# Column hat grids by one DMA transfer an image, two product buffers, and another order of the stages

## The diff under test

The column hats are no longer split, widened on TensorE and copied by ScalarE. One transfer an image reads the image's 28 rows of `angle`, each of them four times, straight into one of two `colhat` buffers of a whole image; the order of the 16 cells in the widened rows and of the taps is changed to suit. `whole` has two buffers. Tiles are merged or moved to make room (`lstd` and `lrec` into `lvar`, `ste` into an area used again later). Numbers in the tables of stages change in most places, so stages stand in another order on all engines.

```diff
@@ -146,14 +146,12 @@
                     f[2 * len(units) * REACH * PH + x, u, :, :, (c_of < x) | (c_of >= x + REACH)] = OUTSIDE
     padded[..., :WIN] = f.reshape(P, len(KS), BH, WIN)
     c["c_factor"] = padded.reshape(P, -1)
-    g = np.zeros((2, M4, len(KS), REACH, M4, len(KS), REACH, PH), np.float16)
+    g = np.zeros((M4, len(KS), REACH, M4, len(KS), PH, REACH), np.float16)
     for n4 in range(M4):
         for k in range(len(KS)):
-            at = TAP_ORDER.index(KS[k])
             for j in range(REACH):
-                g[0, n4, k, j, n4, at, j, :] = 1
-                g[1, n4, k, j, n4, at, :, j] = 1
-    c["c_widen"] = g.reshape(2, M4 * len(KS) * REACH, M4, WHOLE).transpose(1, 0, 2, 3).reshape(M4 * len(KS) * REACH, -1)
+                g[n4, k, j, n4, k, :, j] = 1
+    c["c_widen"] = g.reshape(M4 * len(KS) * REACH, -1)
     sel = np.zeros((2, M4, E1, E1 // M4, M4, C, M4), np.float16)
     for m in range(M4):
...
@@ -223,31 +221,32 @@
 BEAT = 18
 
 
-START_STAGES = (("pairsum", 1, 1, range(SH)), ("xsplit", 5, 1, (0, 1)), ("krow", 9, 9, range(1, YL)), ("kernel", 13, 1, range(SH, 2 * SH)),
-                ("pairsum", 21, 1, range(SH, 2 * SH)), ("kernel", 25, 1, range(2 * SH, 3 * SH)),
-                ("weights", 45, 1, (0,)), ("clear", 48, 1, (0,)), ("clear", 64, 1, (1,)))
-NORM_STAGES = (("mean0", 1.5, 1), ("centre0", 2, 1), ("square0", 3.5, 1), ("sum0", 4.5, 1), ("root0", 6, 1), ("scale0", 7, 1),
-               ("norm0", 10.5, 2), ("xsplit", 12, 2))
-
-
-FIRST_STAGES = (("mean1", 2, 1), ("centre1", 2, 1), ("square1", 3, 1), ("sum1", 3.5, 1), ("root1", 5, 1), ("scale1", 6, 1),
-                ("norm1", 8, 2), ("logits", 9, 2), ("max", 10, 1), ("exp", 11, 1), ("keep0", 12, 1), ("keep1", 12.5, 1),
-                ("keep2", 14, 1), ("keep3", 14.5, 1), ("keep4", 16, 1), ("gates_t", 17, 2), ("pooled", 19, 1),
-                ("hidden", 20, 1), ("hidden_t", 21.5, 1), ("experts", 23, 1), ("expert_t", 24, 1), ("mix", 25.5, 2),
-                ("mean2", 26.5, 1),
-                ("centre2", 27, 1), ("square2", 28, 1), ("sum2", 29.5, 1), ("root2", 30, 1), ("scale2", 30.5, 1))
-PLACE_STAGES = (("high2", 32.5, 1), ("low2", 33, 1), ("norm2", 34.5, 2), ("affine", 36, 4), ("sine", 37.5, 1), ("offsets", 38.5, 1), ("places", 40, 4),
-                ("split", 43.5, 1))
-PLACES_LATER = 12
-GRID_AT = 44.5
-
-LAST_STAGES = (("deform_t", 0, 2), ("mean3", 3, 1), ("centre3", 4, 1), ("square3", 5, 1), ("sum3", 6, 1), ("root3", 7, 1),
-               ("scale3", 8, 1), ("norm3", 11, 1), ("router", 13, 1), ("shift", 13, 1), ("rexp", 15, 1),
-               ("top0", 16, 9), ("top1", 17, 9),
-               ("top2", 18, 9), ("top3", 20, 9), ("top4", 21, 9), ("top5", 22, 9), ("top6", 23, 9), ("top7", 24, 9),
-               ("top8", 25, 9),
+START_STAGES = (("pairsum", 0, 1, range(SH)), ("xsplit", 5, 1, (0, 1)), ("krow", 8, 9, range(1, YL)), ("kernel", 12, 1, range(SH, 2 * SH)),
+                ("pairsum", 21, 1, range(SH, 2 * SH)), ("kernel", 24, 1, range(2 * SH, 3 * SH)),
+                ("weights", 45, 1, (0,)), ("clear", 47, 1, (0,)), ("clear", 61, 1, (1,)))
+NORM_STAGES = (("mean0", 1.5, 1), ("centre0", 2, 1), ("square0", 3.5, 1), ("sum0", 4.5, 1), ("root0", 6, 1), ("scale0", 6, 1),
+               ("norm0", 11, 2), ("xsplit", 12, 2))
+
+
+FIRST_STAGES = (("mean1", 2, 1), ("centre1", 2, 1), ("square1", 3.5, 1), ("sum1", 3.5, 1), ("root1", 6, 1), ("scale1", 6, 1),
+                ("norm1", 8, 2), ("logits", 9.5, 2), ("max", 11, 1), ("exp", 11.5, 1), ("keep0", 12.5, 1), ("keep1", 12.5, 1),
+                ("keep2", 14, 1), ("keep3", 15, 1), ("keep4", 17, 1), ("gates_t", 17.5, 2), ("pooled", 19.5, 1),
+                ("hidden", 20.5, 1), ("hidden_t", 21.5, 1), ("experts", 22.5, 1), ("expert_t", 23.5, 1), ("mix", 24.5, 2),
+                ("mean2", 26, 1),
+                ("centre2", 27, 1), ("square2", 27.5, 1), ("sum2", 27.5, 1), ("root2", 29, 1), ("scale2", 29.5, 1))
+PLACE_STAGES = (("high2", 32, 1), ("low2", 33, 1), ("norm2", 34.5, 2), ("affine", 36, 4), ("sine", 37.5, 1), ("offsets", 38.5, 1), ("places", 39.5, 4),
+                ("split", 43, 1))
+COLUMNS_AHEAD = 1
+PLACES_LATER = 14
+GRID_AT = 45
+
+LAST_STAGES = (("deform_t", 0, 2), ("mean3", 3, 1), ("centre3", 3, 1), ("square3", 5, 1), ("sum3", 5, 1), ("root3", 7, 1),
+               ("scale3", 8, 1), ("norm3", 12, 1), ("router", 13, 1), ("shift", 13, 1), ("rexp", 15, 1),
+               ("top0", 16, 9), ("top1", 16, 9),
+               ("top2", 19, 9), ("top3", 19, 9), ("top4", 19, 9), ("top5", 22, 9), ("top6", 23, 9), ("top7", 24, 9),
+               ("top8", 24, 9),
                ("top_t", 27, 9))
-COPIES_AT = (14, 14), (14, 14)
+COPIES_AT = (17, 17), (15, 14)
 SPREAD_AT = (27, 45)
 LOWER_ROWS = YB + 4
...
@@ -277,8 +276,10 @@
         late = PLACES_LATER if b == BLK - 1 else 0
         for i in range(2 * M4):
             g = 2 * M4 * b + i
-            at += [(beside(s + GRID_AT + late + i), "colhat", g), (beside(s + GRID_AT + late + i + 0.5), "rowhat", g)]
-            if i % 2:
+            at.append((beside(s + GRID_AT + late + i + 0.5), "rowhat", g))
+            if i % 2 == 0:
+                at.append((beside(s + GRID_AT + late + i - COLUMNS_AHEAD), "columns", g // 2))
+            else:
                 at.append((beside(s + GRID_AT + late + i + 1), "whole", g // 2))
                 at.append((beside(s + GRID_AT + late + i + 1), "rows", g // 2))
...
@@ -379,12 +380,11 @@
         dconv_hi = sb(ctx, "dconv_hi", [P, TAPS, 2 * C], F16)
         dconv_lo = sb(ctx, "dconv_lo", [P, TAPS, 2 * C], F16)
         factor = sb(ctx, "factor", [P, len(KS), BH, P], F16)
-        ste = sb(ctx, "ste", [P, 4, 96])
         ste_hi = sb(ctx, "ste_hi", [P, 4, 96], F16)
         ste_lo = sb(ctx, "ste_lo", [P, 4, 96], F16)
         QP = M4 * len(KS) * REACH
         disp = sb(ctx, "disp", [96 + PH, 2, QP])
-        widen = sb(ctx, "widen", [QP, 2, M4, WHOLE], F16)
+        widen = sb(ctx, "widen", [QP, M4, WHOLE], F16)
         bn = sb(ctx, "bn", [P, 6, 2])
         router = sb(ctx, "router", [P, M4 * E1])
...
@@ -401,9 +401,9 @@
         info = sb(ctx, "info", [96 + PH, PIX])
         angle = sb(ctx, "angle", [QP, PIX])
         hat = sb(ctx, "hat", [QP, PIX])
-        part = [sb(ctx, f"part{i}", [QP, PIX], F16) for i in range(4)]
-        colhat = sb(ctx, "colhat", [WHOLE, CHUNK])
-        whole = sb(ctx, "whole", [WHOLE, PIX])
+        part = [sb(ctx, f"part{i}", [QP, PIX], F16) for i in range(2)]
+        colhat = sb(ctx, "colhat", [WHOLE, 2, PIX])
+        whole = sb(ctx, "whole", [WHOLE, 2, PIX])
         whole_hi = sb(ctx, "whole_hi", [WHOLE, 2, PIX], F16)
...
@@ -597,6 +600,15 @@
                     sp.dma_start(rows_dve[b % 2][part * half:(part + 1) * half, n4], src[0:half, w % 2]).then_inc(rows_in[w % 2], 16)
                     sp.dma_start(rows_act[b % 2][part * q:(part + 1) * q, n4], src[half:WHOLE, w % 2]).then_inc(rows_in[w % 2], 16)
 
+            def columns(w):
+
+                b, n4 = divmod(w, M4)
+                sp.wait_ge(hat_ready, 4 * b + 4)
+                if w >= 2:
+                    sp.wait_ge(whole_ready, 2 * (w - 1))
+                sp.dma_start(colhat[:, w % 2], angle[n4 * QP // M4:(n4 + 1) * QP // M4, None].broadcast_to(
+                    [QP // M4, REACH, PIX])).then_inc(columns_in[w % 2], 16)
+
             def channel_copies(r):
 
...
@@ -645,16 +657,15 @@
 
                 if b:
                     pool.wait_ge(filled, NUMBER["rowhat", 2 * M4 * b - 1] + 1)
-                for i, src in enumerate((hat, angle)):
-                    pool.wait_ge(high_ready, 2 * b + i + 1)
-                    nc.gpsimd.tensor_tensor(part[2 * i + 1][:], src[:], part[2 * i][:], ALU.subtract).then_inc(rest_ready, 1)
+                pool.wait_ge(high_ready, b + 1)
+                nc.gpsimd.tensor_tensor(part[1][:], hat[:], part[0][:], ALU.subtract).then_inc(rest_ready, 1)
 
             def whole_rests(w):
 
                 if w >= 2:
                     pool.wait_ge(rows_in[w % 2], 64 * (w // 2))
                 pool.wait_ge(wholehi_ready, w + 1)
-                nc.gpsimd.tensor_tensor(whole_lo[:, w % 2], whole[:], whole_hi[:, w % 2], ALU.subtract).then_inc(wholelo_ready, 1)
+                nc.gpsimd.tensor_tensor(whole_lo[:, w % 2], whole[:, w % 2], whole_hi[:, w % 2], ALU.subtract).then_inc(wholelo_ready, 1)
 
             def strips(h):
...
@@ -953,10 +965,11 @@
                 fl, n = fill_of("rowhat", g)
                 w, j = divmod(g, 2)
                 dve.wait_ge(filled, n)
-                dve.wait_ge(colhat_ready, g + 1)
-                if w and j == 0:
-                    dve.wait_ge(wholelo_ready, w)
-                nc.vector.tensor_tensor(whole[:, j * CHUNK:(j + 1) * CHUNK], fl[0:WHOLE, 0:CHUNK], colhat[:], ALU.mult).then_inc(whole_ready, 1)
+                if j == 0:
+                    dve.wait_ge(columns_in[w % 2], 16 * (w // 2 + 1))
+                    if w >= 2:
```

(63 more changed lines are left out.)

## The program it belongs to

```python
y = yy[None, None, :, None] + dy[None, :, None, None] + off_y
x = xx[None, None, None, :] + dx[None, :, None, None] + off_x
y0 = jnp.floor(y); x0 = jnp.floor(x)
wy = y - y0;       wx = x - x0
...
return v00 * ((1 - wy) * (1 - wx))[None] + v01 * ((1 - wy) * wx)[None] \
     + v10 * (wy * (1 - wx))[None] + v11 * (wy * wx)[None]
...
out = jnp.einsum('nckhw,ock->nohw', samp, dconv_w.reshape(O, C, 9))
```

## The kernel as it stood

| | us |
|---|---|
| median of 3 runs (532.72 to 539.27) | 534.4 |
| the profiled execution | 532.01 |
| its span in the trace | 530.2 |
| TensorE busy (share of the span) | 451.2 (85%) |
| VectorE busy | 342.9 (65%) |
| ScalarE busy | 283.4 (53%) |
| GpSimd busy | 124.9 (24%) |
| share of the chain that ended last: TensorE, VectorE, GpSimd, ScalarE | 55%, 21%, 8%, 8% |

### Profiler output for the unedited kernel

The page is one execution under the profiler, slowest core; times in us unless marked ns, Lnnn a source line. Parts: engine busy times, 40 slices in busy tenths (PEclk is TensorE's granted clock), DMA queues, the critical chain, the costliest instruction groups (busy, mean ns, idle before and its releaser), DMA issues.

```text
span 530.2 us, 18088 instructions
## 1 busy us (share of the span) xinstructions
PE 451.2 (85%) x7872; PEld 332.4 (63%) x7872; DVE 342.9 (65%) x659; ACT 283.4 (53%) x488; POOL 124.9 (24%) x123
## 2 busy tenths in 40 slices
PE   0389979998899688988898798999987999899767
PEld 0367647755566476856777576767765787767432
DVE  5978834462435455574337778847699486996783
ACT  5233352356757659686765695455753336443411
POOL 1373260114134200354024512005422021000100
PEclk9999989997999799997999897999998899999766
DMA  8200100000002200022001151000260001400230
GB/s 227 68 1 0 48 9 1 1 1 0 1 1 54 56 9 2 3 56 56 2 2 44 42 129 39 4 18 2 71 159 23 2 19 28 115 2 19 62 78 31
DMA packets 13144, 19.70 MB, mean 37 GB/s; under 512 B 2669, under 2 KB 12033, under 8 KB 13033
## 3 DMA queue, kind: packets, MB, share of 16 engines
q1 hardware_dynamic: 13066, 18.54, 13.5%
HBM read 4.89 MB, written 1.61 MB: 12 GB/s over the span
## 4 chain that ended last, share of the span: by engine, by line
PE 55%; DVE 21%; POOL 8%; ACT 8%; issue 6%; DMA 1%; SPq 0%; DVEq 0%; ACTq 0%; POOLq 0%
PE bank L1441 10%; PE bank L1596 6%; PE bank L1642 6%; PE bank L1617 5%; POOL whole_lo L657 3%; DVE sw L968 3%; PE bank L1705 2%; PE bank L1563 2%; PE bank L1554 2%; PE bank L1688 2%; PE bank L1576 2%; PE bank L1530 2%; DVE gx L1061 2%; PE bank L1487 2%; POOL cur L668 1%
## 5 line engine op out<-in xcount | busy, mean ns | idle before, releaser
L968 DVE TENSOR_TENSOR sw<-bank,small 119x448 f32<-119x448 f32 x112 | 69.2, 618 | 39.3 <-PE bank L1596 38.3
L1617 PE MATMUL bank<-dconv_hi,cur 128*128 128x64 f16 (+1 forms) x784 | 68.6, 199 | 0.0
L1617 PE MATMUL bank<-dconv_lo,cur 128*128 128x64 f16 (+1 forms) x784 | 66.9, 199 | 0.9 <-issue 0.8
L1642 PE MATMUL bank<-sw,zw 119*32 119x56 f32 x3136 | 63.2, 221 | 0.0
L1617 PEld LDWEIGHTS bank<-dconv_hi,cur 128*128 128x128 f16 x784 | 58.8, 100 | 0.3 <-issue 0.2
L1297 ACT ACTIVATE sw<-bank 119x448 f32<-119x448 f32 x84 | 45.9, 546 | 23.1 <-PE bank L1596 23.1
L1304 ACT ACTIVATE zw<-bank 119x512 f32<-119x512 f32 x56 | 33.2, 593 | 44.7 <-PE bank L1617 44.5
L1617 PEld LDWEIGHTS bank<-dconv_lo,cur 128*128 128x128 f16 x784 | 56.3, 100 | 1.1 <-issue 1.1
L1596 PE MATMUL bank<-rows_dve,factor 128*128 128x112 f16 x448 | 43.0, 220 | 15.5 <-DVE sw L968 15.2
L1642 PEld LDWEIGHTS bank<-sw,zw 119*32 119x32 f32 x3136 | 46.8, 112 | 10.9 <-issue 5.6
L1596 PEld LDWEIGHTS bank<-rows_dve,factor 128*128 128x128 f16 x448 | 28.1, 100 | 28.9 <-DVE sw L968 20.1
(11 more groups left out here) (195 smaller groups left out, 987.3 us busy)
## 6 DMA issues: line engine op xcount, KB each, us to landing
xc<-mc SPq DMA_DIRECT2D x32, 196.0 KB, 3.8
tok<-in_x SPq DMA_DIRECT2D x4, 392.0 KB
rows_dve<-whole_hi SPq DMA_DIRECT2D x16, 98.0 KB, 2.1
rows_dve<-whole_lo SPq DMA_DIRECT2D x16, 98.0 KB, 2.2
out<-yout SPq DMA_DIRECT2D x8, 196.0 KB, 1.9
rows_act<-whole_hi SPq DMA_DIRECT2D x16, 73.5 KB, 2.2
rows_act<-whole_lo SPq DMA_DIRECT2D x16, 73.5 KB, 2.3
factor<-in_c_factor SPq DMA_DIRECT2D x1, 896.0 KB
```

What stands on the lines that cost most here:

```text
L968: nc.vector.tensor_tensor(sw[st % 2][:, u].rearrange("p t n a x -> p (t n a) x"), bank[n % 2][0:WIN, 0:size].rearrange("p (k x) -> p k x", ...
L1617: ins = mm(to[:, :, pair * 2 * C:(pair + 1) * 2 * C], src, w[:, k:k + n], start=kk % ZSPLIT == 0 and pair == 0 and w is dconv_hi, stop=kk ...
L1642: ins = mm(to[n4 * C:(n4 + 1) * C], zw[:, v % 2, kk, n4 * C:(n4 + 1) * C], sw[st % 2][:, ks, :, n4, step_place(v)], start=False, stop=kk = ...
```

## Timing with the edit

New time over old: 0.9677, so faster.

| kernel | median us | runs | ratio to the kernel before, 95% interval |
|---|---|---|---|
| before | 535.75 | 4 | 1 |
| after | 517.17 (512.59 to 518.4) | 4 | 0.9677 [0.9628, 0.9727] |

The change makes the kernel 3.2% faster. The profiled execution of after took 512.59 us, its span is 510.8 us.

What follows compares the result with a forecast made beforehand. The prediction took TensorE as nearly always busy in the sampling grids, interrupted by a loop over VectorE, ScalarE and GpSimd. It summed 534.4 - 8 - 4 - 2 = 520.4 us and predicted 520 us, range 509 to 530.

Steps and rivals of the forecast that it cites:

- The new order of the stages: Changed stage tables on all engines: could not be priced, so 0 us was put on it.
- 32 x 0.33 = 10.6 us, I count 8: Sampling grids, L1576: 64 of 128 widening matmuls removed, 0.33 us a pair on the chain; 8 us counted.
- I count 4: Second product buffer takes away VectorE's 15.9 us wait for the low half; TensorE has other work in much of it.
- 2 in all: One of two subtractions ahead of a block's grids goes: 1.6 us a block, partly refilled by the new transfer.
- it should land about when it is wanted: 16 added column transfers of 351 KB, 4 to 6 us each, start about one image ahead, images 6.0 us apart.
- the loop over the engines: In the grids: product on VectorE, high half on ScalarE, low half on GpSimd, only then the next product; interrupts TensorE.
- ScalarE's relief: 32 evacuations removed, which stood 14.7 us waiting for the single column buffer; ScalarE rarely the limit, so nothing counted.

Runs made afterwards that it cites:

- early and place tables only: Kernel before with the new stage numbers of first convolution, norms, gates, experts, hats and grids; last experts and channel copies as before: 526.07 us, ratio 0.9873.
- early and last tables only: Kernel before with the new stage numbers of first convolution, norms, gates, experts, last experts and channel copies; hats and grids as before: 534.34 us, ratio 1.004.

## Afterwards

### Why the prediction was right, and where its steps were wrong

The forecast was 520 us (509 to 530), faster by over 2%. The measured time is 517.17 us against 535.75, ratio 0.9677 [0.9628, 0.9727]. The main cause is one that the forecast had put at zero: the order of the stages. With the new order alone, and not one instruction of the grids changed, the kernel took 522.51 us, ratio 0.9765 [0.9697, 0.9834]: 12.6 us. All that the forecast counted on, in the old order, gave ratio 0.9855 [0.9816, 0.9894]: 7.8 us. The forecast summed 14 us for it. One error was 6 us too much, the other 12.6 us too little, and that the total came out right was luck.

- "The new order of the stages I can't price, and put 0 on it." This step failed. TensorE takes its work from a table, in order, and stands where a producer of another engine is placed too late. Before, it was idle for 5.2 us between 110 and 160 us, most of it in a gap of 3.23 us in front of the transposes of the norm behind the experts; with the new order alone the same stretch has 0.6 us idle, and the windows of the deformable convolution start at 176.6 us instead of 183.1. The stretch of the windows then takes 296.0 us instead of 303.7, with TensorE idle 24.0 us instead of 31.2. Over the whole span of the profiled executions its idle time fell from 79.0 to 71.2 us, and the busy time of the same 7872 matmuls from 451.2 to 444.5 us, at a mean clock of 0.944 instead of 0.936. Which waits gave the 7.2 us in the windows isn't traced: the largest one there, TensorE's for VectorE's window product, fell only from 15.7 to 14.8 us.
- Why this order works isn't a matter of one stage. The new numbers up to the norm behind the experts alone gave 1.0032 [0.9995, 1.0069], the new numbers of hats, grids and last experts alone 1.0117 [1.0054, 1.018], slower; the numbers up to the norm together with those of hats and grids gave 0.9873 [0.9844, 0.9901], and with the last experts' too 0.9765. With the norm alone moved ahead, the gap at 120 us went and one of 2.1 us stood at 150 us, where TensorE waits for the split of the hats; with the later stages alone moved, the gap of 3.2 us at 120 us stayed.
- The gap could be read ahead, its worth could not: counted from this gap, the new numbers up to the norm were expected to bring the kernel to 523 to 527 us, and it took 536.35.
- "32 x 0.33 = 10.6 us, I count 8" for the removed matmuls was too much, as far as the new order shows. The changed kernel with its row hats widened twice, so again 64 more matmuls on TensorE, took 519.18 us against 517.17, 1.9 us more with overlapping intervals (0.9712 [0.965, 0.9774] and 0.9677 [0.9628, 0.9727]), and at most about 6 us by these intervals. The price of a pair on the chain, 0.33 us, was read rightly and is the same after; but part of the added work goes into TensorE's idle time, 69.4 us with it and 75.6 without in the profiled executions.
- "I count 4" for the second product buffer was too much as well: with one buffer the changed kernel took 513.77 us, 0.9612 [0.9556, 0.9669], no slower, though VectorE then waits 7.7 us for the low halves.
- "2 in all" for the subtraction on GpSimd that goes, less what the new transfer fills again. Subtractions of this kind took 5.6 us of the chain before, in two of the four blocks, and none in the changed kernel; column transfers took 11.0 us of it. No run tried this term by itself.
- The transfers, "it should land about when it is wanted", 4 to 6 us. This held for VectorE: it waited for one of 16, by 3.7 us. That one was the third of the first block, which stands in SyncE's queue behind the row stores of the first image, as the forecast said. But the chain that ended last goes through three of them (4.62, 2.37 and 4.02 us), so they weren't free, and the loop over the engines that the second buffer was to open closes through them.

What lies behind the 5 to 8 us of the structure isn't settled by these runs. With the column hats on TensorE and ScalarE again, but two product buffers and the new order, the ratio was 0.9735 [0.9702, 0.9767]; that leaves 0.6% (0.9735 to 0.9677) for the transfer in place of 64 matmuls, 32 evacuations and 8 splits and subtractions, and 0.3% for the buffer, each within the intervals. ScalarE's relief, 22 us less busy, was not tried by itself, nor were the merged tiles.

The Trainium skill (Perfetto Trace Analysis, Identifying the Most-Contended Engine) holds weight-load busy time, beside the share of peak FLOP/s, for a better measure of distance to the limit than matmul busy time. Here neither busy share tells the two kernels apart: 85% for matmuls and 63% for weight loads before, 85% and 63% after, at 3.2% less time.

### What to carry to other kernels

Where every engine runs a fixed order, list first where the busiest engine stands idle, what it waits for, and where that producer is placed. A new order isn't worth zero because it can't be priced: give it a range of its own, and measure it alone. The gaps tell where to look and not how much comes of it. A wait on a less loaded engine, or a group of matmuls that the chain names, isn't worth its whole length for standing there: here 10.6 us of matmuls came to about 2 us, at most 6. And tables that place producers and consumers must be moved and tested together, since each half alone was worth nothing or less.

### What the runs showed of the hardware

A gap can cost more than its length, by the granted clock behind it. Before, TensorE was busy 8.67 and 8.10 us of the two windows from 110 to 130 us, with one gap of 3.23 us up to 121.9 us, and the second window had a clock of 0.66: about two thirds of it (0.34 / 0.5) at the lower of the two levels, 1.2 GHz. The 16 small transposes behind the gap took 284 ns each by their median; with the new order, without the gap and at a clock of 1.00, the same 16 took 207 ns. The length of the gap doesn't give the clock by itself: behind one of 3.24 us up to 125.6 us, with the late stages alone moved, the window had 0.83. The Trainium skill (TensorE: Matmul & The Clock Gate, What's actually happening) says that the gate sets the rate by how busy TensorE has been recently; the trace agrees, 0.66 behind the gap and 1.00 in the same window without it.

The mean clock of the whole span differs with the order alone: over the runs compared it was 0.9425 with the new order (522.51 us) and 0.9265 with its early and place tables only (526.07 us), for the same matmuls. It doesn't rank kernels by time. The kernel before had 0.934 to 0.937, the whole change 0.931 (0.924 to 0.943 in its four executions), and the early and last tables only 0.938 at 534.34 us. Whether removing TensorE work lowers the clock, and so takes back part of what it saves, wasn't tried by itself: the changed kernel had 0.934 with 64 matmuls added and 0.939 with the column hats on TensorE again, both inside the spread of its own executions.

The same 659 VectorE instructions were busy 355.8 us with the new order and 342.9 us before. Part of it is in the centring of the norms: the eight instructions that write `z` (98x512) took 686 ns each by their mean before and 908 ns with the new order. What slowed them wasn't tried.
